# Normalisation and routing folded into the neighbouring stages of a two-layer block with mixtures of experts

### What does this kernel compute?

```python
# x (8, 256, 256), ctx_1024 (8, 256, 256); fp32 throughout
x = x + L0_xattn(ctx_1024, layernorm(x))      # 16 heads of 64, queries from x, keys and values from both
x = x + L0_ffn(layernorm(x))
x = x + L1_xattn(layernorm(x), ctx_1024)      # 16 heads of 16, biases
x = x + L1_ffn(layernorm(x))                  # 8 experts, each takes its best 64 tokens of a batch

def L0_ffn(h):                                # h: 2048 tokens x 256, E = 16 experts, F = 512
    logits = h @ w_router.T                   # 2048 x 16
    _, top_idx = top_k(logits, 1)
    scores = sigmoid(logits) * one_hot(top_idx)
    gate, up = split(einsum(scores.T[:, :, None] * h, gate_up_proj))
    expert_out = (up * silu(gate)) @ down_proj
    shared = silu(h @ w_gate.T) * (h @ w_up.T) @ w_down.T
    return shared + expert_out.sum(experts)
```

### What does the change do?

The second stage is gone. The shared weights are loaded during the first stage into the two buffers (`g.spare`) that its own weights came through. Mean and inverse deviation of a batch are computed by GpSimd in the sixth step of the next batch, those of the last batch by VectorE at the start of the mixture. To let that in, `centre` and `scale` of the next input batch move one step earlier. In the mixture, normalising, transposing, splitting and the logits are done between the products of the first shared group. The logits come from rounded and remainder parts: `xT_h` against both halves of the router side by side (32 columns), `xT_l` against the rounded half (16 columns), for both halves of the inner dimension, so four matmuls per tile. Ranking starts with the last chunk of group 0 instead of ahead of its first. The fourth shared group runs ahead of the experts with the other three.

```diff
-        raw = [sb(f"a_raw{i}", [P, 3 * KC * N // 2]) for i in range(2)]
+        raw = g.spare
...
+                sp.wait_ge(w_ready, PIECES + OUT_PIECES)
+                for i, (w, name) in enumerate(zip(g.shared_raw, ("gate", "up"))):
+                    sp.dma_start(w, io[f"L0_ffn_w_{name}_T"].rearrange("(c p) n -> p c n", p=P)).then_inc(stored, 16)
+                down_dram = io["L0_ffn_w_down_T"].rearrange("(i c p) n -> p i c n", i=2, p=P)
+                for i, w in enumerate(g.shared_raw[2:]):
+                    sp.dma_start(w, down_dram[:, i]).then_inc(stored, 16)
                 with sp.Fori(2, NB) as b:
                     load(b)
-                sp.wait_ge(stored, 16)
+                sp.wait_ge(stored, 16 * 5)
...
+                def measure(b):
+
+                    at = bass.ds(2 * b, 2)
+                    pool.wait_ge(added, b + 1)
+                    link(pool.tensor_copy(done[:, :, :], g.x[:, at, :]))
+                    link(pool.tensor_scalar(next_mean[:, :], total_of(done[:, :, :], halved[:, 0:2, :]), 1.0 / D, None, ALU.mult))
+                    link(pool.tensor_tensor(done[:, :, :], done[:, :, :], next_mean[:, :].unsqueeze(2).to_broadcast([P, 2, D]), ALU.subtract))
+                    link(pool.tensor_tensor(done[:, :, :], done[:, :, :], done[:, :, :], ALU.mult))
+                    link(pool.tensor_scalar(next_var[:, :], total_of(done[:, :, :], halved[:, 0:2, :]), 1.0 / D, EPS, ALU.mult, ALU.add))
+                    root(2, next_rstd[:, :], next_var[:, :], next_tmp[:, :], next_guess[:, :])
+                    pool.tensor_copy(g.mean[:, at], next_mean[:, :])
+                    pool.tensor_copy(g.rstd[:, at], next_rstd[:, :])
...
                         if last < 2:
+                            if r == 1:
+                                centre(b + 1)
                             if r == 2:
-                                centre(b + 1)
-                            if r == 3:
                                 scale(b + 1)
+                        if r == 6 and not first:
+                            measure(b - 1)
...
-def norm_and_route(nc, g, io):
...
-    EARLY = 3
+    EARLY = 4
...
+        router, router_hl = sb("r_router", [P, KC, E]), sb("r_router_hl", [P, KC, 2, E], F32R)
+        SPLITS = [(g.shared_h[i][:, :, :], g.shared_l[i][:, :, :], g.shared_raw[i]) for i in range(2)]
+        SPLITS += [(g.shared_h[2][:, 2 * i:2 * i + 2, :], g.shared_l[2][:, 2 * i:2 * i + 2, :], g.shared_raw[2 + i]) for i in range(2)]
...
+        logit_ps = sum_ps[1][:, :, :].rearrange("p i (t h e) -> p (i t) h e", h=2, e=E)
+        logits = within
...
+                sp.dma_start(router[:, :, :], io["L0_ffn_w_router_T"].rearrange("(c p) e -> p c e", p=P)).then_inc(r_in, 16)
+
+                sp.wait_ge(sl_set, 4)
...
+                for i in range(len(SPLITS)):
+                    high_w, low_w, raw_w = SPLITS[i]
+                    pool.wait_ge(sh_set, i + 1)
+                    pool.tensor_tensor(low_w, raw_w, high_w, ALU.subtract).then_inc(sl_set, 1)
+                    if i == 1:
+                        pool.wait_ge(rh_set, 1)
+                        pool.tensor_tensor(router_hl[:, :, 1, :], router[:, :, :], router_hl[:, :, 0, :], ALU.subtract).then_inc(rl_set, 1)
...
+                def turn_x(b):
+                    pe.wait_ge(x_normed, b + 1)
+
+                    wait(pe, x_low, b - 1)
+                    for kc in range(KC):
+                        for t in range(2):
+                            ins = pe.transpose(small[b % 2][:, kc, t * P:(t + 1) * P],
+                                               g.xn[:, 2 * b + t, kc * P:(kc + 1) * P], g.ident[:, :])
+                    ins.then_inc(x_turned, 1)
+
+                def find_logits(b):
+                    pe.wait_ge(x_low, b + 1)
+                    for t in range(2 * b, 2 * b + 2):
+                        at = slice(t * P, (t + 1) * P)
+                        for kc in range(KC):
+                            pe.matmul(logit_ps[:, t, :, :], g.xT_h[:, kc, at], router_hl[:, kc, :, :], start=(kc == 0), stop=False)
+                            ins = pe.matmul(logit_ps[:, t, 0, :], g.xT_l[:, kc, at], router_hl[:, kc, 0, :], start=False, stop=(kc == KC - 1))
+                    if b == NB - 1:
+                        ins.then_inc(logits_done, 1)
+
                 def shared(n, first):
 
                     wait(pe, hidden_set, n - 1)
+                    if n % FC == 0 and n // FC * 2 < NB:
+                        pe.wait_ge(x_low, 2 * (n // FC) + 2)
+                    if n == 0:
+                        pe.wait_ge(sl_set, 1)
                     product(gate_ps[n % 2], 0, n, gated)
+                    if n < NB // 2:
+                        if n == 0:
+                            pe.wait_ge(rl_set, 1)
+                        find_logits(2 * n)
+                        if 2 * n + 2 < NB:
+                            turn_x(2 * n + 2)
+                    if n == 0:
+                        pe.wait_ge(sl_set, 2)
                     product(up_ps[n % 2], 1, n, upped)
+                    if n < NB // 2:
+                        find_logits(2 * n + 1)
+                        if 2 * n + 3 < NB:
+                            turn_x(2 * n + 3)
                     if n % FC == 0 and n > first:
+                        if n == FC:
+                            pe.wait_ge(sl_set, 4)
+
+                            pe.wait_ge(hot_set, 1)
                         down(n // FC - 1)
...
+                turn_x(0)
+                turn_x(1)
                 for n in range(FC * EARLY):
                     shared(n, 0)
-                    if n == 0:
+                    if n == FC:
                         count()
                 down(EARLY - 1)
...
+                def high_w(i):
+                    act.activation(SPLITS[i][0], SPLITS[i][2], ACT.Copy).then_inc(sh_set, 1)
+
+                def take_high(b):
+                    act.wait_ge(x_turned, b + 1)
+                    act.activation(g.xT_h[:, :, b * S:(b + 1) * S], small[b % 2][:, :, :], ACT.Copy).then_inc(x_high, 1)
+
+                high_w(0)
+                act.wait_ge(r_in, 16)
+                act.activation(router_hl[:, :, 0, :], router[:, :, :], ACT.Copy).then_inc(rh_set, 1)
+                take_high(0)
+                high_w(1)
+                take_high(1)
+                high_w(2)
+                high_w(3)
                 for n in range(FC * EARLY):
                     silu_of(n)
-                    if n == 0:
+                    if 2 * n + 2 < NB:
+                        take_high(2 * n + 2)
+                    if n == 4:
                         act.wait_ge(top_set, 1)
                         act.activation(score[:, :], top[:, :], ACT.Sigmoid).then_inc(score_set, 1)
                     high_of(n)
-                    if n == 0:
+                    if 2 * n + 3 < NB:
+                        take_high(2 * n + 3)
+                    if n == 4:
                         act.wait_ge(score_set, 1)
-                    if n < 4:
-                        weigh_rows(range(n * NT // 4, (n + 1) * NT // 4))
-                    else:
-                        if n == 4:
+                    if n in range(4, 8):
+                        weigh_rows(range((n - 4) * NT // 4, (n - 3) * NT // 4))
+                    elif n >= 8:
+                        if n == 8:
                             act.wait_ge(raw_set, 1)
-                        if n - 4 < len(splits):
-                            act.activation(splits[n - 4][0][:, :, :], raw[n - 4][:, :, :], ACT.Copy).then_inc(wh_set, 1)
+                        if n - 8 < len(splits):
+                            act.activation(splits[n - 8][0][:, :, :], raw[n - 8], ACT.Copy).then_inc(wh_set, 1)
...
                 def route(part):
                     if part == 0:
-                        dve.tensor_reduce(top[:, :], g.logits[:, :, :], AX.X, ALU.max).then_inc(top_set, 1)
+                        dve.wait_ge(logits_done, 1)
+                        link(dve.tensor_copy(logits[:, :, :], logit_ps[:, :, 1, :]))
+                        link(dve.tensor_tensor(logits[:, :, :], logit_ps[:, :, 0, :], logits[:, :, :], ALU.add))
+                        dve.tensor_reduce(top[:, :], logits[:, :, :], AX.X, ALU.max).then_inc(top_set, 1)
                         dve.wait_ge(top_set, 1)
-                        link(dve.tensor_tensor(hot[:, :, :], g.logits[:, :, :], along(top[:, :], E), ALU.is_equal))
+                        link(dve.tensor_tensor(hot[:, :, :], logits[:, :, :], along(top[:, :], E), ALU.is_equal))
                         dve.wait_ge(const_set, 3)
                         link(dve.tensor_tensor(hot[:, :, :], hot[:, :, :], over(order[:, :], NT), ALU.mult))
...
+                def apply(b):
+                    for t in range(2 * b, 2 * b + 2):
+                        ins = dve.tensor_scalar(g.xn[:, t, :], g.x[:, t, :], g.mean[:, t:t + 1], g.rstd[:, t:t + 1],
```

(102 more changed lines are left out.)

### What did one profiled run look like?

One profiled execution on the slowest core, in us unless ns is written; L12 is line 12 of the kernel. 1 busy time (PEld: TensorE's weight loads), 2 busy tenths in 40 slices (PEclk: granted clock), 3 DMA queues, 4 the chain that ended last, 5 costly groups with the idle time before them and its releaser, 6 DMA issues. The chain is left out here.

```text
span 1665.4 us, 28264 instructions
## 1 busy us (share of the span) xinstructions
PE 1474.3 (89%) x9884; PEld 1207.8 (73%) x9884; DVE 949.4 (57%) x1786; ACT 881.1 (53%) x2200; POOL 571.1 (34%) x640
## 2 busy tenths in 40 slices
PE   4999999989999999957899996599999629999995
PEld 4787877878787878656799885456655518888885
DVE  5676767666667666654311115477778654444442
ACT  3786867777777777734211113466665214444442
POOL 6514141313223230134100006223221016777874
PEclk9999999999999999968899998699999659999998
DMA  4300000000000000013389983000000223444542
GB/s 140 116 1 13 8 1 20 1 22 1 20 1 20 2 1 2 1 38 111 101 298 320 317 299 61 19 14 8 14 2 1 99 72 102 127 122 120 125 118 31
DMA packets 74430, 120.25 MB, mean 72 GB/s; under 512 B 6992, under 2 KB 55120, under 8 KB 74288
## 3 DMA queue, kind: packets, MB, share of 16 engines
q1 hardware_dynamic: 63584, 101.76, 18.6%
q0 software_dynamic: 10704, 16.65, 4.9%
HBM read 99.78 MB, written 18.61 MB: 71 GB/s over the span
## 5 line engine op out<-in xcount | busy, mean ns | idle before, releaser
L483 ACT ACTIVATE a_p<-a_s,a_negmax 128x512 f32<-128x512 f32 x256 | 176.0, 688 | 131.3 <-DVE a_negmax L607 70.8
L607 DVE TENSOR_REDUCE a_negmax<-a_s 128x1 f32<-128x512 f32 x256 | 176.5, 689 | 83.9 <-PE a_s L346 80.0
L250 POOL TENSOR_TENSOR a_o_l<-a_o,a_o_h 128x256 fp32r<-128x256 f32 x64 | 47.0, 734 | 402.2 <-ACT a_o_h L508 401.3
L1490 ACT ACTIVATE h_probs<-h_scores,h_negmax 128x256 f32<-128x256 f32 x256 | 117.8, 473 | 83.5 <-DVE h_negmax L1657 83.5
L355 PEld LDWEIGHTS a_t<-ident,a_p 128*128 128x128 f32 x1024 | 123.5, 142 | 52.0 <-issue 25.1
L355 PE MATMUL a_t<-ident,a_p 128*128 128x128 f32 x1024 | 158.7, 278 | 0.7 <-DVE a_pT L622 0.7
L1902 POOL TENSOR_TENSOR n_w_l<-n_raw,n_w_h 128x768 fp32r<-128x768 f32 x64 | 118.2, 1848 | 75.2 <-ACT n_w_h L1945 75.2
L373 PE MATMUL a_out_p<-a_pT,a_v 128*64 128x256 f32 x1024 | 124.6, 385 | 0.0
L345 PE MATMUL a_s<-a_k_hl,a_q_hh 128*128 128x512 f32 x256 | 106.6, 417 | 2.5 <-issue 1.8
L1657 DVE TENSOR_REDUCE h_negmax<-h_scores 128x4 f32<-128x1024 f32 x64 | 78.1, 1222 | 49.6 <-PE h_scores L1584 49.6
L1595 PEld LDWEIGHTS h_turned<-ident,h_probs 128*128 128x128 f32 x512 | 55.3, 142 | 64.5 <-issue 45.6
(11 more groups left out here) (336 smaller groups left out, 4278.6 us busy)
## 6 DMA issues: line engine op xcount, KB each, us to landing
e_w_in<-in_L_ffn_gate_up_proj SPq DMA_DIRECT2D x31, 1024.0 KB, 7.0
n_raw<-in_L_ffn_w SPq DMA_DIRECT2D x64, 384.0 KB, 3.0
e_w_out<-in_L_ffn_down_proj SPq DMA_DIRECT2D x31, 512.0 KB, 5.3
rows_in<-a_zeros SPq DMA_DIRECT2D x1, 3968.0 KB, 15.5
e_rows<-rows_in SPq DMA_DIRECT2D x31, 128.0 KB, 5.4
rows_out<-e_result POOLq DMA_DIRECT2D x31, 128.0 KB, 4.8
a_both<-in_ctx SPq DMA_DIRECT2D x8, 256.0 KB, 2.8
a_both<-in_x SPq DMA_DIRECT2D x8, 256.0 KB, 3.0
```

Of the source, the lines that this page charges most:

```text
L483: act.activation(probs[j][:, :], scores[j % 2][:, :], ACT.Exp, bias=negmax[:, j:j + 1], accum_out=total[:, r % 2, j % 2, j // 2:j // 2 + 1 ...
L607: dve.tensor_reduce(negmax[:, j:j + 1], scores[j % 2][:, :], AX.X, ALU.max, negate=True).then_inc(max_set, 1)
L1490: ins = act.activation(probs[s % 4][:, j, :], scores[s % 2][:, j // 2, j % 2, :], ACT.Exp, bias=negmax[:, s % 4, j:j + 1], accum_out=total ...
```

### What were the times without the change?

| What | Value |
|---|---|
| Median of three runs | 1660.61 us (1660.37 to 1664.4) |
| Profiled execution | 1667.16 us, span 1665.4 us |
| TensorE busy | 1474.3 us (89%) |
| VectorE busy | 949.4 us (57%) |
| ScalarE busy | 881.1 us (53%) |
| GpSimd busy | 571.1 us (34%) |
| Mean granted TensorE clock | 0.94 |

### What was predicted before the run?

The chain was taken to run through the second stage, TensorE in the shared groups, then GpSimd's gathers. 29 us gained against 15, 17 and 1 us added, with 1.3 back, was called 4 us of loss: 1665 us, range 1650 to 1681.

### Did it help?

Run time went down by 1.0%.

The changed kernel takes 1645.38 us (median of four executions, 1640.09 to 1649.03), the kernel before 1662.43 us beside it (1660.37 to 1664.4). The ratio is 0.9895, with a 95% interval of 0.9863 to 0.9927: 17 us faster, where 1665 us had been forecast.

What follows compares the result with a forecast made beforehand.

Steps and rivals of the forecast that it cites:

- GpSimd's new work there: During the attention: computing the moments on GpSimd should hide, since it is busy 34% of the span, costing perhaps 1 us.
- The sum for the rest: Whole kernel: shared groups end near 829 us, 4 us later, the tail gives 1.3 back; overall 4 us of loss.
- The fourth group ahead of the experts: Ahead of the experts: four chunks at 10.6 us and a down product at 5.8 us, with gaps 17 us of TensorE.
- 1.3 us given back behind them: Behind the experts: the gathers stay at about 30 us, and only the last shared sum goes, 1.3 us.
- The removed stage: Between the attention's last sum and the first gate product: 36 us shrinks, first product near 725 us, 29 us earlier.
- Transposes and logits inside the first group: On TensorE in group 0: 48 transposes at 6 to 12 us and 64 logit matmuls at about 8 us, together 15 us.
- The strongest case for a faster kernel: Early mixture: absorbed routing and scatter waits and a full-clock group 0 end the shared groups near 815 us; kernel 1650 us.

### Why was the prediction wrong?

It forecast 1665 us, with 1650 us as the lowest, and the kernel takes 1645.38 us. The step that failed is one that it didn't take. It followed the chain from the second stage on, and of the attention it said only that GpSimd's new work there should hide, at 1 us. The diff also starts the mean and scaling of the next input one attention step earlier, and this was given no term.

**The main cause is that move.** Before, TensorE waited seven times, 16.5 us together, for GpSimd to scale the next input, and behind four of these gaps the granted clock fell (0.77 and 0.81 in the eight microseconds around the first, 1.7 us lost). With the move alone, in the otherwise unchanged kernel, the wait was gone, the attention ended 20.5 us earlier and the kernel took 1638.17 us against 1662.38. With everything but the move it took 1665.32 us, and with the move too 1645.38 us. The Trainium skill, in TensorE: Matmul & The Clock Gate, section Why this matters for your kernels, warns of idle gaps between bursts of matmuls that bring the lower clock back, but of longer ones than these 2.3 to 2.4 us. Here four of seven such short gaps were followed by it, and the measurement decides.

**The sum for the rest came out close, partly by luck.** It gave a loss of 4 us for the dissolved stage and the early fourth group together (its terms add up to 15 + 17 + 1 - 29 - 1.3 = 2.7 us); the kernel with both and without the move lost 3 us (1665.32 against 1662.38). In its terms:

- The fourth group ahead of the experts was put at 17 us of TensorE, and 1.3 us given back behind them, where it had run under the gathers. With the group back behind the experts the changed kernel took 1629.25 us instead of 1645.38, so the placement costs 16 us. Without the move the same step is 17 us (1665.32 against 1648.63). This step was right, and it is why the change brings less than its first part alone.
- The removed stage was put at 29 us, with the first gate product 8 us behind the attention's end. It came 9.0 us behind it, where it had been 36.5: 27.5 us.
- Transposes and logits inside the first group were put at 15 us, for 48 transposes and 64 logit matmuls. There are only four transposes per batch (the 1.94 us had been for two batches), so 24 moved behind the first product, not 48, and half of that term's 6 to 12 us was never there. With the dissolved stage alone (no move, the fourth group behind the experts) the stretch from the first gate product to the last sum ahead of the experts took 76.8 us. In the kernel before it had taken 71.6 us, 5.2 us less. With the move alone, where the instructions there are those of the kernel before, it took 63.2 us, 13.6 us less. The baseline of the prediction held a wait of 6.6 us that the other one doesn't have, so what the term is worth stays open between 5 and 14 us.
- In its medians the dissolved stage alone gained 14 us (1648.63 against 1662.38), as 29 less 15 does. Part of that is luck: the 15 us rest on twice the transposes that moved, and GpSimd's moments, put at 1 us "since it is busy 34% of the span", lengthened the attention by about 4 us (721.0 against 717.2 us).
- Those moments didn't hide in the last batch. GpSimd was in them from 675 to 689 us, and the remainders of three heads came out together at 689.17 us:

```profile
674.72 0.73 POOL L273 TENSOR_TENSOR a_o_l<-a_o,a_o_h 128x256 fp32r<-128x256 f32 x1 [8.16 <-ACT a_o_h L533]
675.39 0.61 POOL L256 COPY a_done<-x 128x512 f32<-128x512 f32 x1
...
689.17 2.08 POOL L273 TENSOR_TENSOR a_o_l<-a_o,a_o_h 128x256 fp32r<-128x256 f32 x3
```

TensorE waited 5.6 us for them in place of 2.3 us, which is most of the 4 us. The Trainium skill, in GPSIMD Engine Reference, section Key points, says that VectorE is about twice as fast at elementwise work. The trace agrees: a subtraction of 128x512 took GpSimd 1.27 us (`a_kvT_l`) and VectorE 0.69 us (`s_hid_l`).

The strongest case for a faster kernel had been 1650 us, if the longer first part of the mixture swallowed TensorE's waits there and ended near 815 us and not 829. The time came out below it, and mainly by another way, the move. That part did run quicker than the sum had it: its last sum came 102.6 us behind the attention's end, which from the 717.2 us of before would be 819.8 us.

### What carries over to other kernels?

Read every hunk of a diff against the chain of waits, also the small ones that only "make room": a shift of one step moved 19 to 24 us, a dissolved stage 9 to 14 us. An engine at 34% can still be what the busiest one waits for, if what it owes has a time in each round; look for waits that recur with the same length, and look at the granted clock behind them. And work that runs under something else, such as a group of products under a gather, is nearly free where it is: pulling it forward cost its full length here, 16 us.

### What was not expected of the hardware?

A standstill of TensorE of only 2.3 us in the middle of dense work was followed by a granted clock of 0.77 and 0.81 over eight microseconds. Gaps of the same length differ in this: four of seven were followed by such a dip, three by none. A standstill of 2.0 us at 355 us was followed by 0.63 in the kernel with the move alone and by 1.00 in the changed kernel. What decides it stays open. And the same instructions between the attention and the experts took 110.1 us in one execution and 101.5 us in another kernel's, 6.6 us of it in a single wait of TensorE for a VectorE product, while GpSimd was issuing the scatter of rows. Why ScalarE and VectorE started late there is left open.
